# Image pieces issued ahead of the constants, and a second place for the second half of the experts behind the last sampled tile

### Which function is being tuned?

```python
h = _L0_tok_ref(x, ...)                                # bilinear samples at predicted points, attention over them
h = h + _L0_attn_ref(_layernorm(h, axis=-1), ...)      # linear attention
h = h + _L0_ffn_ref(_layernorm(h, axis=-1), ...)       # experts:
    hid = relu(einsum('bsh,ehf->bsef', x, w1) + b1)
    expert_out = einsum('bsef,efh->bseh', hid, w2) + b2
    moe = sum(topk_w * expert_out[the two chosen])
```

### Which lines change?

The identity matrix and the first two image chunks are issued first. The interpolation matrix follows the second chunk, then the other constants in lots of 14 between a chunk's load and the store of the chunk before. TensorE waits only for the identity matrix ahead of the first chunk, for the interpolation matrix ahead of that chunk's first interpolation, and for all constants behind the eighth chunk. In the last body the second half's `up` moves ahead of the first half's `down`, writes to `sa` (the two banks of `xa` and `st`, now one tensor) and its ReLU writes to `hid_end`, which lies on `wbuf[0]`; so each half has banks and a buffer of its own.

```diff
+CONSTS_A_CHUNK = 14
+        hid_end = wbuf[0][:, :, :, :].rearrange("p k s c -> p (k s c)").rearrange("p (a n f) -> p a n f", a=2, f=F)
-        xa = pb("xa", 512)
-        st = pb("st", 512)
+        sa = pb("sa", 1024)
+        xa, st = sa[:, 0:512], sa[:, 512:1024]
...
-            sp.wait_ge(consts_ready, 1)
-            const(id_sb[:, :], ident)
...
+            def constants():
+                sp.dma_start(interp_sb[:, :], interp).then_inc(interp_in, 16)
+                sp.wait_ge(consts_ready, 1)
+                for a in range(2):
+                    const(id2[a * C:(a + 1) * C, :], ident[0:C, 0:C])
+                    yield
...
                 for k in range(CHUNKS):
                     load(n, k)
+                    if k:
+                        for _ in itertools.islice(consts, CONSTS_A_CHUNK):
+                            pass
                     if k:
                         store(n, par, k - 1)
...
+            sp.dma_start(id_sb[:, :], ident).then_inc(ident_in, 16)
+            body(0, 0, out1=False, out0=False, consts=constants())
...
+                        if k == 0 and not past(n, 1, 0):
+                            pe.wait_ge(interp_in, 16)
...
-                if past(i, 2 * S2, 2 * g + h):
-                    pe.wait_ge(h_relu, i * (2 * S2) + 2 * g + h)
+                same = 0 if sampled or 2 * g + h == 0 else 1
+                if past(i, 2 * S2, 2 * g + h - same):
+                    pe.wait_ge(h_relu, i * (2 * S2) + 2 * g + h - same)
...
+                elif 2 * g + h == 1:
+                    pe.wait_ge(sT_taken, PAIRS * S2)
+                    pe.wait_ge(xa_emptied, PAIRS * XA_USES)
+                bank = hb if sampled or h == 0 else sa
...
                     if not first:
                         up(i - 1, g, 0, not last)
                     next(attn, None)
+                    if last:
+                        up(i - 1, g, 1, False)
...
-                    if not first:
-                        up(i - 1, g, 1, not last)
+                    if not (first or last):
+                        up(i - 1, g, 1, True)
...
-            pe.wait_ge(consts_in, NCONST_INC)
-            pe.wait_ge(consts_ready, 2)
+            pe.wait_ge(ident_in, 16)
             for k in range(CHUNKS):
                 for _ in chunk(0, k):
                     pass
+            pe.wait_ge(consts_in, NCONST_INC)
+            pe.wait_ge(consts_ready, 2)
...
-                if past(i, 2 * S2, 2 * g + h):
-                    act.wait_ge(h_used, i * (2 * S2) + 2 * g + h)
+                same = 0 if sampled or 2 * g + h == 0 else 1
+                if past(i, 2 * S2, 2 * g + h - same):
+                    act.wait_ge(h_used, i * (2 * S2) + 2 * g + h - same)
+                to, bank = (hid[:, :, :, :], hb) if sampled or h == 0 else (hid_end, sa)
...
                         relu(i - 1, g, 0, not last)
                     next(attn, None)
+                    if last:
+                        relu(i - 1, g, 1, False)
```

More of the change, by code:

```diff
@@ L1 @@
+import itertools
 import math
@@ L162, in build @@
         yb = pb("yb", 512)
+        ident_in = sem("ident_in")
+        interp_in = sem("interp_in")
         consts_in = sem("consts_in")
@@ L272, in _ @@
[L272 to L294, removed]
+            def constants():
[4 more added lines that the diff above has]
+                    yield
+                const(ref_sb[:, :], ref)
+                yield
+                const(mask_sb[:, :], headmask)
+                yield
+                const(desc_sb[:, :], descend)
+                yield
+                for j in range(2):
+                    const(wqo[j * C:(j + 1) * C, j * C:(j + 1) * C], wqT)
+                    yield
+                    const(wqo[j * C:(j + 1) * C, 2 * C + j * O1:2 * C + (j + 1) * O1], wo1)
+                    yield
+                    const(wkv[j * C:(j + 1) * C, 0:C], wkT)
+                    yield
+                    const(wkv[j * C:(j + 1) * C, C:2 * C], wvT)
+                    yield
+                for t in range(TILES):
+                    const(wo2bd[t * O1:(t + 1) * O1, t * 16:(t + 1) * 16], wo2)
+                    yield
+                    const(b2bd[t * E:(t + 1) * E, t * C:(t + 1) * C], b2_in)
+                    yield
+                for dst, src, n in ((bo1_sb, bo1, O1), (lng_sb, lng, O1), (lnb_sb, lnb, O1), (bo2_sb, bo2, 2 * PT),
+                                    (bout, bout_in, C), (gout, gout_in, C), (gamma, gamma_in, C), (beta, beta_in, C)):
+                    const(dst[:, 0:n], src.rearrange("(a n) -> a n", a=1).to_broadcast([128, n]))
+                    yield
+                for a in range(2):
+                    of = w1_in.rearrange("c (q a f) -> c q a f", a=2, f=F)
+                    const(w1[a * C:(a + 1) * C - 1, :, :], of[0:C - 1, :, a, :])
+                    yield
+                    const(w1[(a + 1) * C - 1:(a + 1) * C, :, :],
+                          b1_in.rearrange("(o q a f) -> o q a f", o=1, a=2, f=F)[:, :, a, :])
+                    yield
+                    const(ek[a * C:(a + 1) * C - 1, :, :], of[C - 1:C, :, a, :].to_broadcast([C - 1, E // 2, F]))
+                    yield
+                for a in range(2):
+                    half = slice(a * C, (a + 1) * C)
+                    first = wqkv_in[0:1, :].to_broadcast([C, 3 * HID])
+                    for to, n0, n1 in ((0, 0, 1), (1, 1, 2), (2, 1, 3)):
+                        cols = slice(n0 * HID, n1 * HID)
+                        const(wqkv[half, to:to + n1 - n0, :].rearrange("c n d -> c (n d)"), wqkv_in[:, cols])
+                        yield
+                        const(wrow[half, to:to + n1 - n0, :].rearrange("c n d -> c (n d)"), first[:, cols])
+                        yield
+                    const(gpre[half, 0:1], gpre_in.rearrange("(n a) -> n a", a=1))
+                    yield
+                    const(gpre[half, 1:2], gpre_in[0:1].rearrange("(n a) -> n a", a=1).to_broadcast([C, 1]))
+                    yield
+                    const(gatew2[a * C:(a + 1) * C - 1, :], gatew[0:C - 1, :])
+                    yield
+                    const(gatew2[(a + 1) * C - 1:(a + 1) * C, :], gateb.rearrange("(a n) -> a n", a=1))
+                    yield
+                    const(gates[0][a * C:(a + 1) * C - 1, 0, :], gatew[C - 1:C, :].to_broadcast([C - 1, E]))
+                    yield
+                const(mk_sb[:, :], mk_in)
+                yield
+                const(mvT[:, 0:HID], mvT_in)
+                yield
+                const(wout[:, 0:C], wout_in)
+                yield
+                const(w2[:, :], w2_in)
+                yield
@@ L332, in store_out, with body @@
                              outb[:, :, :]).then_inc(out_stored, 16)
-            def body(n, par, out1=True, out0=True):
+            def body(n, par, out1=True, out0=True, consts=iter(())):
                 for k in range(CHUNKS):
                     load(n, k)
+                    if k:
+                        for _ in itertools.islice(consts, CONSTS_A_CHUNK):
+                            pass
                     if k:
@@ L344, in body @@
                     store_out(n - 2, 0)
-            body(0, 0, out1=False, out0=False)
+            sp.dma_start(id_sb[:, :], ident).then_inc(ident_in, 16)
+            body(0, 0, out1=False, out0=False, consts=constants())
+            assert 16 * count[0] == NCONST_INC, count[0]
             body(1, 1, out1=False, out0=False)
@@ L598, in up, with down @@
                         half = slice(a * C, (a + 1) * C)
-                        last = mm(hb[:, a * 512 + n * F:a * 512 + (n + 1) * F], w1[half, 4 * h + n, :], xgT[half, 4 * h + n, :],
+                        last = mm(bank[:, a * 512 + n * F:a * 512 + (n + 1) * F], w1[half, 4 * h + n, :], xgT[half, 4 * h + n, :],
                                   start=True, stop=True)
                 last.then_inc(h_filled, 1)
-            def down(i, g, h):
+            def down(i, g, h, sampled):
                 pe.wait_ge(h_relu, i * (2 * S2) + 2 * g + h + 1)
@@ L613, in down @@
                         e = 8 * h + 2 * n + a
-                        last = mm(yb[a * C:(a + 1) * C, 0:128], w2[:, e * C:(e + 1) * C], hid[:, a, n, :],
+                        last = mm(yb[a * C:(a + 1) * C, 0:128], w2[:, e * C:(e + 1) * C], (hid if sampled or h == 0 else hid_end)[:, a, n, :],
                                   start=(h == 0 and n == 0), stop=(h == 1 and n == 3))
@@ L662, in body @@
                     if not first:
-                        down(i - 1, g, 0)
+                        down(i - 1, g, 0, not last)
                     next(side, None)
-                    if not first:
-                        up(i - 1, g, 1, not last)
+                    if not (first or last):
+                        up(i - 1, g, 1, True)
                     next(attn, None)
@@ L671, in body @@
                     if not first:
-                        down(i - 1, g, 1)
```

(22 more changed lines are left out.)

### Where does the old version spend its time?

One profiled execution on the slowest core, in us unless ns is written; L12 is line 12 of the kernel. 1 busy time (PEld: TensorE's weight loads), 2 busy tenths in 40 slices (PEclk: granted clock), 3 DMA queues, 4 the chain that ended last, 5 costly groups with the idle time before them and its releaser, 6 DMA issues.

```text
span 3489.5 us, 90046 instructions
## 1 busy us (share of the span) xinstructions
PE 3103.2 (89%) x36896; PEld 2676.2 (77%) x36896; DVE 2794.5 (80%) x4768; ACT 2122.0 (61%) x4401; POOL 2345.8 (67%) x2052
## 2 busy tenths in 40 slices
PE   2475999999999999999999999999999999999987
PEld 1354788888788888878788888878788787877776
DVE  1148889897988889798988889898898979889963
ACT  1233666666666666667666666767666666766554
POOL 0177777777676777767776777767677776767700
PEclk9988999999999999999999999999999999999999
DMA  4795866849395675939576593948668493853300
GB/s 137 232 313 163 255 221 195 254 143 314 115 283 177 207 238 166 296 108 297 167 233 211 182 281 120 319 133 257 203 192 253 142 307 121 279 158 94 97 5 7
DMA packets 681990, 686.98 MB, mean 197 GB/s; under 512 B 76156, under 2 KB 599408, under 8 KB 665072
## 3 DMA queue, kind: packets, MB, share of 16 engines
q1 hardware_dynamic: 583280, 412.66, 38.3%
q0 software_dynamic: 98304, 268.57, 24.4%
HBM read 406.34 MB, written 274.73 MB: 195 GB/s over the span
## 4 chain that ended last, share of the span: by engine, by line
PE 52%; DVE 20%; ACT 11%; DMA 6%; issue 4%; POOL 4%; SPq 4%; DVEq 0%; POOLq 0%; ACTq 0%
PE hb L599 10%; PE yb L614 9%; PE st L455 7%; ACT hid L910 6%; DMA img<-x_dram 5%; PE hb L473 5%; PE xa L391 5%; DVE wbuf L1038 4%; POOL gath L368 4%; DVE kv_sb L1038 3%; PE xa L413 2%; PE xt L391 2%; PE cb L391 2%; PE cb L536 2%; PE cb L550 2%
## 5 line engine op out<-in xcount | busy, mean ns | idle before, releaser
L368 POOL DMA_INDIRECT gath<-corner_map,idx x2048 | 2345.5, 1145 | 967.9 <-issue 618.5
L1038 DVE TENSOR_TENSOR wbuf<-gath,w 128x1024 f32<-128x1024 f32 x512 | 615.6, 1223 | 153.7 <-PE st L455 87.8
L910 ACT ACTIVATE hid<-hb 128x1024 f32<-128x1024 f32 x512 | 524.8, 1025 | 245.5 <-PE hb L599 242.9
L614 PE MATMUL yb<-hid,w 128*64 128x128 f32 x8192 | 566.8, 279 | 69.8 <-ACT hid L910 51.5
L599 PE MATMUL hb<-xgT,w 64*128 64x128 f32 x8192 | 591.4, 284 | 15.5 <-ACT kv_sb L708 13.3
L599 PEld LDWEIGHTS hb<-xgT,w 64*128 64x128 f32 x8192 | 507.7, 188 | 111.2 <-issue 108.0
L614 PEld LDWEIGHTS yb<-hid,w 128*64 128x64 f32 x8192 | 443.5, 137 | 154.8 <-ACT hid L910 115.7
L391 PE MATMUL xa<-id_sb,img 128*128 128x128 f32 x2048 | 346.2, 295 | 125.0 <-DVE outb L1382 58.8
L455 PE MATMUL st<-id_sb,wbuf 128*128 128x128 f32 x3328 | 430.6, 281 | 23.1 <-DVE wbuf L1038 23.1
L708 ACT ACTIVATE rows<-xa 128x512 f32<-128x512 f32 x512 | 306.8, 599 | 204.2 <-PE xa L391 203.1
L455 PEld LDWEIGHTS st<-id_sb,wbuf 128*128 128x128 f32 x3328 | 369.2, 143 | 52.0 <-issue 26.9
(11 more groups left out here) (192 smaller groups left out, 4081.1 us busy)
## 6 DMA issues: line engine op xcount, KB each, us to landing
corner_map<-rows SPq DMA_DIRECT2D x224, 1024.0 KB
img<-x_dram SPq DMA_DIRECT2D x128, 1024.0 KB
gath<-corner_map,idx POOLq DMA_INDIRECT x2048
corner_map<-rows SPq DMA_DIRECT2D x32, 960.0 KB
out_dram<-outb SPq DMA_DIRECT2D x32, 256.0 KB
interp_sb<-interp_dram SPq DMA_DIRECT2D x1, 1024.0 KB
w<-w_dram SPq DMA_DIRECT2D x1, 512.0 KB
w<-w_dram SPq DMA_DIRECT2D x2, 252.0 KB
```

Source lines behind the costliest of these rows:

```text
L368: pool.indirect_dma_start(gath[s][:, p, :], None, corner_maps[par].rearrange("y x c -> (y x) c"), bass.IndirectOffsetOnAxis(idx[par][:, g, ...
L614: last = mm(yb[a * C:(a + 1) * C, 0:128], w2[:, e * C:(e + 1) * C], hid[:, a, n, :], start=(h == 0 and n == 0), stop=(h == 1 and n == 3))
L910: nc.scalar.activation(hid[:, :, :, :].rearrange("p a n f -> p (a n f)"), hb[:, :], ACT.Relu).then_inc(h_relu, 1)
L1038: return V.tensor_tensor(out_, a, b, op)
```

### How fast was the old version?

| | |
|---|---|
| time, median of 3 (lowest to highest) | 3498.13 us (3495.01 to 3501.16) |
| the profiled execution: time, span | 3491.26 us, 3489.5 us |
| TensorE, VectorE, ScalarE, GpSimd busy | 89%, 80%, 61%, 67% of the span |
| mean granted clock of TensorE | 0.981 |
| 20 to 40 us: TensorE busy, DMA share | 0.00 us, 0.34 |
| 80 to 100 us: TensorE busy, DMA share | 13.00 us, 1.04 |
| 180 to 220 us, 220 to 260 us: granted clock | 0.83, 0.75 |
| 3420 to 3460 us: TensorE, ScalarE busy | 35.11 us, 21.02 us |

### What was expected?

The prediction took two changed stages, start and end, to lie on the path that sets the end, with the loop between only moving earlier: 3498 - 36 - 8 = 3454 us; it predicted 3455 us, range 3443 to 3468 us.

### Did it help?

Faster: a run takes 1.1% less time than it did.

The kernel took 3461.40 us, the median of 4 runs (3447.63 to 3462.68), against 3499.64 us before (4 runs, 3495.01 to 3502.17). The ratio is 0.9888, with a 95% interval from 0.9862 to 0.9914: 38.2 us less by the medians. The execution whose profile is shown was the quickest of the four, 3447.63 us with a span of 3445.8 us, so a part of its lead over the span of before (43.7 us) is the spread between executions; the stages have to be compared one by one.

The account below looks back on a forecast made before the run.

Parts of the forecast that it names:

- the start: From kernel start to the first query product: it should come at about 102 us instead of 138.46 us, a 36 us gain.
- the end: Expert tiles of 6.82 us each: both ReLUs run beside TensorE's work, saving 0.5 us a tile, 8 us over 16 tiles.
- Both mechanisms: Images issued ahead of constants bring the query product 36 us earlier; ReLUs with own banks and buffers save 8 us.
- The first load: First chunk's load goes out at once, so its transposes come at about 9 us, giving back some 50 us.
- the price of the lots: Constants queued ahead of five chunk stores: about 3 us each beyond a chunk's 10 us, 12 to 15 us in all.
- The 102 us of the forecast: Time at which TensorE's first query product should come, against 138.46 us before.
- the attention in the first eight: In the first eight of the 16 end tiles, attention may keep part of the 8 us gain.
- The way to a slower kernel: Small constants between 1 MB transfers stretch chunks from 10 to over 17 us; ending near 3510 us; chance of slower 0.01.
- VectorE's set-up: At the start, expected to run beside the last chunks; in the slower case it adds behind the last constant.

### Why was the prediction right, and which terms were off?

The forecast was 3455 us, 44 us less, by 36 us at the start and 8 us at the end; measured are 3461.40 us, 38.2 us less, and by stage in the profile 31.9 and 7.0 us. Both mechanisms were right: work that waited behind the constants starts earlier, and a ReLU leaves the chain at the end. The sizes came near in part by luck, as errors in both directions offset each other.

**The main cause is the start.** Before, TensorE began at 58.77 us, behind all constants and their set-up, with the DMA engines idle for 49.9 of the first 138.46 us; with the images ahead of the constants it begins at 6.20 us and reaches the first query product at 106.54 us. With the start changed alone the kernel took 3466.78 us against 3498.78 us, 32.0 us less, with the query product at 106.23 us: what is won there arrives at the end, as the prediction said when it put this product ahead of all that follows.

**The first load was expected at 9 us and landed by 6.2 us.** The estimate took the 9.13 us of a load among stores; here, with no stores in flight, only the identity matrix, the second piece and the first constants, it took 4.87 us in the chain of waits. That error was to the good, 3 us.

**The step that was mis-sized is the price of the lots, the 14 constants issued at a time between a chunk's load and a store: 12 to 15 us expected, 20.7 us measured on the same footing.** The prediction set 8 us of constants and 5 us of stores and load against the 10 us that a chunk takes, and charged 3 us for each of five lots. The eight chunks took 79.7 us before and 100.3 us after, which is the 20.7 us; 52.6 us of earlier start less 20.7 us is the 31.9 us of gain. Only four steps from chunk to chunk were lengthened, by 4.4, 6.9, 7.9 and 4.3 us over the 9.6 us of an undisturbed one, 23.5 us together. A store-to-store round of the queue lasted 16.0 us: 9.2 us for the lot, and 6.7 us for two stores and a load. Both terms could be read larger in the trace of before: there the six rounds of two stores and a load took 4.9 to 7.6 us of the queue, 6.4 us on average, and single constants took up to 1.18 us, not 0.60 us. The prediction also treated the lots as a matter of issuing alone. With the constants issued by GpSimd the chunks still lost 13.8 us, while the DMA share stood at 1.03, and the query product came at 98.39 us, 8.2 us earlier. So about a third of the 23.5 us was issuing, and the larger part probably transfers that must fit somewhere. Summing the DMA share over the stage would have given an estimate of the least time: 88.6 us of DMA work before and 89.5 us after, so, if the same transfers keep the engines busy as long, the query product comes at about 89 us at the earliest. The 102 us of the forecast granted 13 us of idle time, and the change left 17.0 us.

**The end was near in sum, by luck, and not in its distribution.** The prediction counted 0.5 us in each of 16 tiles and said that the attention in the first eight may keep part. The last eight gained 7.1 us: 64.7 us to the end before, 57.7 us after. Of that, 5.5 us are seven tiles at 0.78 us each, and 1.6 us the last tile with the output behind it. The first eight show no gain in these two profiles: from the last sampled tile's averaging on VectorE to the first `up` of the ninth tile it is 71.4 us before (3353.39 to 3424.76 us) and 71.4 us after (3316.69 to 3388.12 us). That the attention alone kept it is not shown, because TensorE's granted clock differed: 0.98 in that stretch before, 0.90 after, and TensorE was busy for 59.3 us before and 61.5 us after. After, four `down`s took 1.97 to 1.98 us in place of 1.09 us, at a granted clock of 0.50, the lower of the two levels (1.2 GHz); the first and the third of them stood behind idle times of TensorE of 3.2 and 3.3 us. Before, one `down` took 1.97 us. In two executions in which the clock of this stretch was 0.93, it took 74.0 us in the old order (start changed alone) and 70.1 us in the new one (constants issued by GpSimd). So the new order may be worth up to some 4 us there, which a lower clock took back; whether the order itself lowers the clock is open. With the end changed alone, the stage from the averaging to the end lost 7.3 us.

One ReLU of a tile's two left the chain, where the prediction had both run beside TensorE. With one pair of banks put back for the last eight tiles, in the new order and with both hidden buffers, a tile took (in one execution) 7.50 us in place of 6.04 us, so without the second pair of banks the order takes no ReLU out of the chain. The second ReLU is still in it, because ScalarE copies the finished output behind it and the next `down` waits for that copy.

**The way to a slower kernel did not come about.** It had every chunk stretched from 10 to over 17 us by constants. Only one step went over 17 us, at 17.5 us, and one more took 16.5 us; the query product came 31.9 us earlier and not later, and VectorE's set-up ran beside the chunks as expected.

What is open: how the 23.5 us divide between issuing and transfer is known from one other arrangement only, where the constants also landed at other times. How long the queue takes to issue a store or a load itself grew while transfers were in flight (0.89 us for two loads at the start, 9.86 us for one at a DMA share of 1.03), so the two can't be parted cleanly. Whether the second hidden buffer is needed beside the second banks was not run. That ScalarE's order is what keeps the second ReLU in the chain is read from the chain; no run changed it.

### What carries over to other kernels?

When work is moved into a stage to fill its idle time, add up the DMA share over the whole stage first: in this case that sum stayed nearly the same when the order changed (89 to 92 us). It gives an estimate of how much there is to gain, and what lies between it and the result is issue time or waits. A queue that issues in order pays for the small transfers put ahead of a load that the next stage waits for: here 14 of them took 9.2 us of a 16.0 us round. Another engine's queue saved the issuing here (8.2 us), not the transfers. A reordering that pulls two stages of a chain together needs a second set of banks: here a tile took 6.04 us with it, and 7.50 us without it, worse than the 6.82 us of the old order.

### What did the runs show of the hardware?

Issuing one DMA was not of fixed cost in these runs. Two 1 MB loads took SyncE's queue 0.89 us together at 1.19 us, with only the identity matrix in flight; one took 2.81 to 3.67 us among stores and constants, and 9.86 us while constants from GpSimd kept the DMA share at 1.03.

The loop between the two stages does the same work in every kernel here, and its length still varied from one profiled execution to another: from the first query product to the last averaging it took 3214.9 us before (138.46 to 3353.39 us), 3210.2 us after, 3224.1 us with the start alone (106.23 to 3330.31 us) and 3221.2 us with the end alone (137.45 to 3358.69 us). That is a spread of 14 us, twice what the end of the kernel gained, and the reason why the end is judged by its own stage and not by the time of the whole.
